# Paired loads for the first two heads, a second staging tile, and float32r preparation turns in an attention kernel

## What was changed

Heads 0 and 1 are loaded as one transfer each of q, k and v (256 B per row instead of 128 B), and W after the loads of head 2. The second preparation unit of head 1 is copied to `parts[0]` instead of `stage`, so that it does not wait for the first unit's DMAs. In steps 0 to 3 ScalarE makes all eight copies; in steps 3 and 5 of every eight, where the preparations of heads 3 and up now fall, VectorE makes one copy. The turns of the parts use float32r operands and an identity of that type. W is transposed in step 15 through a unit of `score_ps`, and VectorE copies it. VectorE makes mask 13 in place of GpSimd.

```diff
-    PREP_STEPS = {1: (0, 1), 2: (11, 12)}
-    PREP_STEPS.update({h: (FIRST_STEP[h] - NB + 2, FIRST_STEP[h] - NB + 4) for h in range(3, HEADS)})
+    PREP_STEPS = {1: (0, 1), 2: (11, 13)}
+    PREP_STEPS.update({h: (FIRST_STEP[h] - NB + 3, FIRST_STEP[h] - NB + 5) for h in range(3, HEADS)})
+    W_STEP = 15
     PREPS = {k: (h, i) for h, ks in PREP_STEPS.items() for i, k in enumerate(ks)}
...
             u.append(("prep", k))
+        if k == W_STEP:
+            u.append(("w", k))
         u += [("qk", k + 2, 0), ("qk", k + 2, 1)]
...
-    DVE_UNITS = [(6, 7), (5, 6, 7), (6, 7), (6, 7), (5, 7), (5, 6, 7), (5, 6), (1, 6, 7)]
+    DVE_UNITS = [(6, 7), (5, 6, 7), (6, 7), (6,), (5, 7), (6,), (5, 6), (1, 6, 7)]
...
+    SCARCE = 4
     def by_dve(s, u):
-        return u in DVE_UNITS[s % len(DVE_UNITS)]
+        return s >= SCARCE and u in DVE_UNITS[s % len(DVE_UNITS)]
...
             pt = sb0("pt", [P, NT, QB])
-            raw = [[sb0(f"raw_{n}{b}", [P, NT, HD]) for n in "qkv"] for b in range(2)]
+            raw_pair = [sb0(f"raw_{n}", [P, NT, 2, HD]) for n in "qkv"]
+            raw = [[t[:, :, b, :] for t in raw_pair] for b in range(2)]
             stage = sb0("stage", [P, CH], F32R)
...
             w_raw = sb0("w_raw", [P, KT, D])
+            ident_r = sb0("ident_r", [P, P], F32R)
             with ExitStack() as masking:
...
         x_landed, w_landed = sem("x_landed"), sem("w_landed")
-        wt_turned, wt_copied = sem("wt_turned"), sem("wt_copied")
         x_added, stats_made, aggregated = sem("x_added"), sem("stats_made"), sem("aggregated")
...
-        DVE_MASKS = tuple(range(8)) + (NT - 1,)
-        POOL_MASKS = tuple(range(8, NT - 1))
+        DVE_MASKS = tuple(range(8)) + (NT - 3, NT - 1)
+        POOL_MASKS = tuple(t for t in range(8, NT) if t not in DVE_MASKS)
         QUARTERS = 4
...
+        def landed(sems, h):
...
+            return (sems[0], 16 * (h // 2 + 1)) if h % 2 == 0 or h == 1 else (sems[1], 16 * (h // 2))
...
+        def staging(h, i):
...
+            return parts[0][:].rearrange("p a r d -> p (a r d)") if (h, i) == (1, 1) else stage[:]
...
         def stand(engine, passed):
...
         def _(sp):
+            def load_pair(n, src, landed):
...
+                sp.dma_start(raw_pair[n][:].rearrange("p t b d -> p t (b d)"), src[:, :, 0:2 * HD]).then_inc(landed, 16)
...
             def load_q(h):
-                sp.dma_start(raw[h % 2][0][:], xt_dram[:, :, head_cols(h)]).then_inc(q_in[h % 2], 16)
+                sp.dma_start(raw[h % 2][0], xt_dram[:, :, head_cols(h)]).then_inc(q_in[h % 2], 16)
             def load_k(h):
-                sp.dma_start(raw[h % 2][1][:], kt_dram[:, :, head_cols(h)]).then_inc(k_in[h % 2], 16)
+                sp.dma_start(raw[h % 2][1], kt_dram[:, :, head_cols(h)]).then_inc(k_in[h % 2], 16)
...
                     sp.wait_ge(pv_done, (LAST_STEP[h - 2] + 1) * PVG)
-                sp.dma_start(raw[h % 2][2][:], vt_dram[:, :, head_cols(h)]).then_inc(v_in[h % 2], 16)
+                sp.dma_start(raw[h % 2][2], vt_dram[:, :, head_cols(h)]).then_inc(v_in[h % 2], 16)
...
                         sp.dma_start(dst[g * HD:(g + 1) * HD, i * CH:(i + 1) * CH].bitcast(F32),
-                                     stage[r * HD:(r + 1) * HD, :].bitcast(F32)).then_inc(replicated, 16)
+                                     staging(h, i)[r * HD:(r + 1) * HD, :].bitcast(F32)).then_inc(replicated, 16)
...
-            load_q(0)
+            load_pair(0, xt_dram, q_in[0])
             load_adj(0)
             load_adj(1)
-            load_qk(1)
-            sp.dma_start(w_raw[:], W.rearrange("(t p) d -> p t d", p=P)).then_inc(w_landed, 16)
             load_adj(2)
             load_adj(3)
-            load_v(0)
-            load_adj(4)
-            load_adj(5)
-            load_v(1)
-            load_adj(6)
-            load_adj(7)
+            load_pair(2, vt_dram, v_in[0])
+            for t in range(4, 8):
+                load_adj(t)
             replicate(1, 0)
+            replicate(1, 1)
             load_adj(8)
             load_adj(9)
-            replicate(1, 1)
             load_qk(2)
+            sp.dma_start(w_raw[:], W.rearrange("(t p) d -> p t d", p=P)).then_inc(w_landed, 16)
             for t in range(10, NT):
...
                 b = h % 2
-                pool.wait_ge(q_in[b], 16 * (h // 2 + 1))
-                pool.wait_ge(k_in[b], 16 * (h // 2 + 1))
+                pool.wait_ge(*landed(q_in, h))
+                pool.wait_ge(*landed(k_in, h))
                 for i in range(2):
...
             pool.wait_ge(const_made, 1)
+            nc.gpsimd.tensor_copy(ident_r[:], ident[:]).then_inc(const_made, 1)
             nc.gpsimd.memset(sum_cols[:], 0.0).then_inc(const_step, 1)
...
                 make_mask(t)
+            pool.wait_ge(replicated, 256)
             split(2)
...
                 for t in range(8):
-                    mm = pe.transpose(banks[t // 4][:, (t % 4) * P:(t % 4 + 1) * P],
-                                      dst[:, t, :, :].bitcast(F32).rearrange("p a b -> p (a b)"), ident[:])
+                    mm = pe.transpose(banks[t // 4][:, (t % 4) * P:(t % 4 + 1) * P].bitcast(F32R),
+                                      dst[:, t, :, :].rearrange("p a b -> p (a b)"), ident_r[:])
                 mm.then_inc(first_filled, 1)
...
                 for t in range(8):
-                    mm = pe.transpose(score_ps[:, slot, t * P:(t + 1) * P],
-                                      parts[i][:, t, :, :].bitcast(F32).rearrange("p a b -> p (a b)"), ident[:])
+                    mm = pe.transpose(score_ps[:, slot, t * P:(t + 1) * P].bitcast(F32R),
+                                      parts[i][:, t, :, :].rearrange("p a b -> p (a b)"), ident_r[:])
+                mm.then_inc(unit_filled, 1)
...
+            def turn_w(slot, n):
...
+                take_unit(n)
+                pe.wait_ge(w_landed, 16)
+                for it in range(KT):
+                    for ot in range(KT):
+                        mm = pe.transpose(score_ps[:, slot, it * D + ot * P:it * D + (ot + 1) * P],
+                                          w_raw[:, ot, it * P:(it + 1) * P], ident[:])
                 mm.then_inc(unit_filled, 1)
...
                         pe.wait_ge(dve_copied, dves(ps, pu))
-                elif u == 2:
-                    pe.wait_ge(wt_copied, 1)
-                else:
+                elif u < 2:
                     pe.wait_ge(far_q, u + 1)
...
                         prep(i, *unit("prep", k), (h - 1) * 4 + i * 2 + 2)
+                    if k == W_STEP:
+                        turn_w(*unit("w", k))
...
                 if g == 0 and s == FIRST_STEP[head_of(s)]:
-                    pe.wait_ge(v_in[b], 16 * (head_of(s) // 2 + 1))
+                    pe.wait_ge(*landed(v_in, head_of(s)))
                 for q in range(4):
...
-            pe.wait_ge(const_made, 5)
+            pe.wait_ge(const_made, 6)
             for i in range(WARM):
...
             turn_first(3, turn_banks)
...
-            pe.wait_ge(w_landed, 16)
-            for it in range(KT):
-                for ot in range(KT):
-                    mm = pe.transpose(turn_ps[2][:, it * D + ot * P:it * D + (ot + 1) * P],
-                                      w_raw[:, ot, it * P:(it + 1) * P], ident[:])
-            mm.then_inc(wt_turned, 1)
             for s, c in ((0, 2), (0, 3), (1, 0), (1, 1)):
...
-            nc.scalar.dma_start(raw[0][1][:], kt_dram[:, :, head_cols(0)]).then_inc(k_in[0], 16)
+            nc.scalar.dma_start(raw_pair[1][:].rearrange("p t b d -> p t (b d)"), kt_dram[:, :, 0:2 * HD]).then_inc(k_in[0], 16)
             nc.scalar.preload_act_table_set("natural_log_exp_and_others")
...
             take_first()
-            act.wait_ge(wt_turned, 1)
-            nc.scalar.copy(wt[:].rearrange("p a b -> p (a b)"), turn_ps[2][:]).then_inc(wt_copied, 1)
             for i in range(QT):
...
                 if c == 0:
-                    act.wait_ge(const_made, 5)
+                    act.wait_ge(const_made, 6)
                 nc.scalar.activation(rstd[:, c * CT:(c + 1) * CT], mean_var[:, c * CT:(c + 1) * CT, 1], ACT.Ln,
...
                     dve.wait_ge(first_filled, 3)
-                else:
+                elif h > 1:
                     dve.wait_ge(replicated, (h - 1) * 256 + i * 128)
-                nc.vector.tensor_copy(stage[:], score_ps[:, slot, :]).then_inc(unit_emptied, 1)
+                nc.vector.tensor_copy(staging(h, i), score_ps[:, slot, :]).then_inc(unit_emptied, 1)
...
+            def take_w(slot, n):
+                dve.wait_ge(unit_filled, n + 1)
+                nc.vector.tensor_copy(wt[:].rearrange("p a b -> p (a b)"), score_ps[:, slot, 0:KT * D]).then_inc(unit_emptied, 1)
...
                         prep(k)
+                    elif kind == "P" and k == W_STEP:
+                        take_w(*unit("w", k))
                     elif kind == "C" and by_dve(k, i):
...
```

## What the kernel has to compute

```python
def _L0_gnn_ref(x1, x2, v, adj):              # HEAD_SIZE = 8, N = 2048
    q = x1.reshape(n, HEAD_SIZE, -1).transpose(1, 0, 2) * SCALE
    k = x2.reshape(n, HEAD_SIZE, -1).transpose(1, 0, 2)
    vv = v.reshape(n, HEAD_SIZE, -1).transpose(1, 0, 2)
    scores = jnp.einsum('hnd,hmd->hnm', q, k)
    scores = jnp.where(adj > 0, scores, NEG_FILL)
    attn = jax.nn.softmax(scores, axis=-1)
    out = jnp.einsum('hnm,hmd->hnd', attn, vv)
    return out.transpose(1, 0, 2).reshape(n, -1)

def _L1_gnn_ref(h, adj, W):
    Wh = h @ W.T
    norms = jnp.linalg.norm(Wh, axis=1, keepdims=True)
    sim = Wh @ Wh.T / (norms * norms.T + EPS)
    mask = (adj > 0) | jnp.eye(N, dtype=bool)
    alpha = jax.nn.softmax(jnp.where(mask, sim, -jnp.inf), axis=1)
    return alpha @ Wh

x = _layernorm(x + _L0_gnn_ref(x, L0_gnn_x2, L0_gnn_v, adj), axis=-1)
x = _layernorm(x + _L1_gnn_ref(x, adj, L1_gnn_W), axis=-1)
```

## The kernel as it stood

| | |
|---|---|
| time, median of 3 runs | 754.91 us (754.89 to 755.13) |
| profiled execution: its time, its span | 753.16 us, 751.4 us |
| granted TensorE clock, mean | 0.986 |
| busy: TensorE, VectorE, ScalarE, GpSimd | 712.1, 623.6, 565.8, 166.0 us |
| DMA | 60.03 MB, 85,264 of 97,372 packets under 512 B |
| VectorE copy of a unit to `pt` (L1106) | 98.6 us in 152, 684 ns each |

### Its profile

The page is one execution under the profiler, slowest core; times in us unless marked ns, Lnnn a source line. Parts: engine busy times, 40 slices in busy tenths (PEclk is TensorE's granted clock), DMA queues, the critical chain, the costliest instruction groups (busy, mean ns, idle before and its releaser), DMA issues. The chain is left out here.

```text
span 751.4 us, 16204 instructions
## 1 busy us (share of the span) xinstructions
PE 712.1 (95%) x6120; PEld 568.6 (76%) x6120; DVE 623.6 (83%) x1091; ACT 565.8 (75%) x860; POOL 166.0 (22%) x203
## 2 busy tenths in 40 slices
PE   6879999999999999999999999999876999999995
PEld 5647777777778778778778777777644899999985
DVE  4978898999899898898988989998745768868777
ACT  4759998898899889889988988998749755634121
POOL 3029991101100100110010000013383222222221
PEclk9899999999999999999999999999999899999999
DMA  9993427601340270253034022466300000000001
GB/s 264 306 227 114 144 82 176 120 16 43 84 129 15 58 197 15 58 152 60 2 80 147 15 57 58 110 118 139 85 0 1 1 1 1 1 29 1 29 1 57
DMA packets 97372, 60.03 MB, mean 80 GB/s; under 512 B 85264, under 2 KB 89616, under 8 KB 95248
## 3 DMA queue, kind: packets, MB, share of 16 engines
q1 hardware_dynamic: 95232, 58.73, 30.8%
q10 hardware_dynamic: 2064, 0.26, 0.3%
HBM read 25.43 MB, written 10.49 MB: 48 GB/s over the span
## 5 line engine op out<-in xcount | busy, mean ns | idle before, releaser
L645 PE MATMUL turn_ps<-ident,prob 128*128 128x128 f32 x2048 | 260.8, 273 | 0.1
L884 ACT ACTIVATE prob<-prob,neg_max 128x2048 f32<-128x2048 f32 x128 | 257.7, 2021 | 0.8 <-DVE neg_max L1079 0.8
L645 PEld LDWEIGHTS turn_ps<-ident,prob 128*128 128x128 f32 x2048 | 237.0, 141 | 26.6 <-issue 0.8
L892 ACT COPY pt<-turn_ps 128x512 f32<-128x512 f32 x360 | 194.0, 604 | 64.5 <-PE turn_ps L645 63.2
L625 PE MATMUL score_ps<-k_hl,q_hl 128*128 128x512 f32 x512 | 185.7, 445 | 12.3 <-DVE neg_max L1079 5.9
L1079 DVE CUSTOM_DVE_ANT_0 prob<-score_ps,mask,neg_max 128x1024 f32<-128x1024 f32 x128 | 164.3, 1284 | 32.0 <-PE score_ps L625 18.4
L1079 DVE CUSTOM_DVE_ANT_0 prob<-score_ps,mask 128x1024 f32<-128x1024 f32 x128 | 155.7, 1216 | 2.5 <-PE score_ps L625 2.2
L693 PE MATMUL o_ps<-pt,raw_v 128*32 128x256 f32 x2048 | 125.7, 386 | 0.3 <-DVE pt L1106 0.3
L625 PEld LDWEIGHTS score_ps<-k_hl,q_hl 128*128 128x128 f32 x512 | 77.6, 191 | 46.5 <-DVE neg_max L1079 34.1
L1106 DVE COPY pt<-turn_ps 128x512 f32<-128x512 f32 x152 | 98.6, 684 | 16.0 <-PE turn_ps L645 13.2
L693 PEld LDWEIGHTS o_ps<-pt,raw_v 128*32 128x32 f32 x2048 | 60.4, 110 | 57.4 <-issue 25.3
(11 more groups left out here) (124 smaller groups left out, 569.7 us busy)
## 6 DMA issues: line engine op xcount, KB each, us to landing
adj_in<-in_adj SPq DMA_DIRECT2D x12, 1024.0 KB, 6.4
mask_kept<-mask SPq DMA_DIRECT2D x16, 512.0 KB, 5.1
q_hl<-stage SPq DMA_DIRECT2D x56, 128.0 KB, 2.3
k_hl<-stage SPq DMA_DIRECT2D x56, 128.0 KB, 2.4
attn<-in_adj SPq DMA_DIRECT2D x4, 1024.0 KB, 9.3
raw_q<-in_x SPq DMA_DIRECT2D x8, 256.0 KB, 6.3
raw_v<-in_v SPq DMA_DIRECT2D x8, 256.0 KB, 3.3
x_raw<-in_x SPq DMA_DIRECT2D x1, 2048.0 KB, 9.7
```

The costliest lines, as they stand in the source:

```text
L645: mm = pe.transpose(turn_ps[bank_of(s, u)][:, j * P:(j + 1) * P], prob[:, (s % 2) * QT + i, (g * TG + j) * P:(g * TG + j + 1) * P], ident[:])
L884: nc.scalar.activation(prob[:, slot, :], prob[:, slot, :], ACT.Exp, bias=neg_max[:, r, 1:2], scale=-1.0, accum_out=row_sum[:, r:r + 1]).th ...
L892: nc.scalar.copy(pt[:, g * TG:(g + 1) * TG, i * P:(i + 1) * P], turn_ps[bank_of(s, u)][:].rearrange("p (a b) -> p a b", a=TG)).then_inc(ac ...
```

## Measured

Run time went down by 0.93%.

The changed kernel took 747.38 us (median of 4 runs, 745.67 to 748.12), against 754.90 us before (4 runs). The ratio is 0.9907, with a 95% interval of 0.9886 to 0.9928. The profiled execution after has a span of 745.5 us, so the two profiles shown differ by 5.9 us of the 7.5 us between the medians.

What follows compares the result with a forecast made beforehand. TensorE was taken as the limit only after the first 60 us, where waits held it and VectorE back. Terms -2.2 - 4.7 - 1.8 - 0.7 - 1.4 + 1.5 = -9.3 us, 8.7 kept: 746.2 us, range 742.0 to 751.0.

Steps and rivals of the forecast that it cites:

- the second staging tile: Second step: VectorE's wait until the single staging tile has been sent out would go, taking away 4.7 us.
- strongest counter-case: Early steps: doubled first loads and masks' transfers on full DMA engines only move gaps; about 757 us, slower given 0.04.
- The paired loads' price at the start: Start: first q and k loads carry twice the bytes on fully busy DMA engines; perhaps 1.5 us later.
- W: Moving W to step 15 takes VectorE's 2.2 us wait off the start; transposes and copy return in a step with room.
- The clock: 40 to 50 us: granted clock was 0.83; without the gap perhaps 0.7 us comes back.
- ScalarE's copies: Three early steps: all eight copies on ScalarE save 0.6 us each, 1.8 us in all.
- The float32r turns: 14 x 8 transposes in float32r: 0.1 us saved a group, 1.4 us.
- Mask 13: The mask of tile 13 was called off the path, with no term in the sum.
- the shifted preparations: Preparations moved to other steps were called off the path, with no term in the sum.

## Afterwards

### Why the total was right and its largest term was credited to the wrong part

The forecast was 746.2 us (742.0 to 751.0), against a measured 747.38 us. The total is right in part by luck: one large effect stood under another part's name, and terms that were too large, too small or missing offset each other.

**The main cause is the paired loads, not the second staging tile.** The forecast put 4.7 us on the second tile, from the wait of VectorE for the DMAs that empty the first one. That wait was real, but its reason was read one step short: it lasted because those DMAs stood behind other transfers on DMA engines that were full (share 1.04 from 30 to 40 us before the change, 0.54 after it). Loading heads 0 and 1 in pairs moves the same q, k and v in 256 B pieces, with half the packets: 7,294 instead of 13,542 packets in the first 30 us, and 9.69 instead of 8.32 MB arrived. The eight DMAs of the first unit then land before the tile is wanted: the four that send k out took a median of 6.5 us from issue to landing before the change and 2.4 us after it, 2.3 us with pairs alone and 6.7 us with single loads put back. Pairing also moves head 1's q, k and v ahead in the queues; how much of this is the size of the packets and how much their place was not separated.

- With one tile put back, the changed kernel took 746.71 us, as fast as with two, and VectorE did not wait.
- With the pairs undone as well, it took 752.23 us, VectorE waited 4.9 us again, and step 1 took 14.3 instead of 9.1 us.
- With pairs alone put into the kernel before, it took 750.23 us against 753.32 us, and the wait was gone.
- With the second tile alone put into the kernel before, it took 756.86 us against 753.87 us: step 1 lost its gap and step 2 got one, a wait of TensorE of 3.4 us for the replicated parts of head 1.

The forecast had named that last outcome, that gaps only move on full DMA engines, as its strongest counter-case, at about 757 us. It describes the tile alone; in the whole change the same DMA engines were relieved. Whether the second tile would have helped with single loads in the new order of transfers, where the second unit no longer stands behind adjacency rows 8 and 9, was not run. The Trainium skill, on the page DMA: Bandwidth & Descriptors, section Why small descriptors are slow (HBM only), says that each packet carries a fixed overhead whatever its size. This case agrees: the mean rate in the first 30 us rose from 277 to 323 GB/s as the packets were halved (321 GB/s with pairs alone), at a DMA share that was no higher.

**The paired loads' price at the start was about right.** Forecast: 1.5 us later. Measured: ScalarE could start on the first k at 7.83 instead of 5.90 us, and with pairs alone step 1 began 1.72 us later. The size is loose: with single loads put back into the changed kernel ScalarE started on k at 7.32 us and step 1 began 1.14 us earlier (29.45 against 30.59 us).

**W.** The forecast took 2.2 us off the start for moving W and let its transposes and copy come back in a step with room. Both halves failed. With pairs alone and W in its early place, TensorE did not idle for W either. Step 1 then began at 31.76 us, against 30.99 in the changed kernel; of these 0.77 us the turns and the copies account for 0.25 and 0.13 when undone, which leaves an estimate of 0.4 us for W's place, no more than two kernels that are alike up to there differ (30.99 and 30.59 us). And step 15 had no room: TensorE spends 0.60 us on the transposes of W and then waits 0.74 us for VectorE, which copies W there. All five kernels that transpose W in step 15 took 8.84 to 8.86 us in it; the three that transpose it at the start took 7.52 us. Beside the pairs, moving W thus cost some 0.9 us by this estimate. What it would be worth with single loads was not tried alone.

**The clock.** The forecast gave back 0.7 us for it. Before, TensorE idled 4.3 us, and the multiplication by v right after it took 3.49 us; after the change it took 1.93 us, which is 1.56 us from that one piece of work. The granted clock from 40 to 50 us went from 0.83 to 1.00: before, it was 0.50 (1.2 GHz, the lower of its two levels) from 45 to 48 us, just after TensorE had idled until 44.21 us, and 1.00 (2.4 GHz) from 49 us on. With the gap brought back by single loads the mean was 0.66. The fall from 20 to 30 us stays (0.79 before, 0.73 after).

**ScalarE's copies** were forecast at 1.8 us and are worth 2.0 us by the start of step 5 when undone: 1.2 and 1.4 us in steps 1 and 2, of which 0.7 us are given back in step 4, where the forecast had 0.6 us in each of three steps. The medians (749.25 against 747.38 us) say 1.9 us, the ratios to before 1.4 us, with overlapping intervals.

**The float32r turns** were forecast at 1.4 us (0.1 us a group). Undone, they cost 2.9 us. A group of eight takes 0.89 instead of 1.04 us, 2.2 us over fourteen groups by the busy times (14.6 less 12.4 us), and TensorE has next to no idle time there to hide it (busy 99.75 of 100 us from 300 to 400 us). From step 11 on the kernel took 425.14 us without them and 421.98 to 423.19 us in the four kernels with them, 2.0 to 3.2 us less. The term was too small by half because nothing in the profile before showed a transpose of this type. The first 0.3 us of it lies ahead of step 5.

**Mask 13 was called off the path, and it is on it.** In steps 9 and 10, where VectorE makes masks 13 and 15, the kernel takes 18.13 instead of 16.45 us. All five profiled kernels with mask 13 on VectorE, the change itself among them, took 17.30 to 18.13 us there; the three with it on GpSimd (before, pairs alone, tile alone) took 16.45 or 16.46 us. So the two steps last 0.85 to 1.68 us longer. The five share other parts of the change, and no run moved mask 13 alone. The earlier start is not the reason: with single loads and one tile the changed kernel reached step 9 at 101.05 us (before: 101.91) and still took 17.30 us there. In the changed kernel the two masks lasted 1.55 and 1.73 us, where with one staging tile they lasted 1.22 us each and the two steps 17.35 us. The two instructions of the changed kernel:

```profile
99.47 1.55 DVE L1104 TENSOR_SCALAR mask<-adj_in 128x2048 bf16<-128x2048 int32 x1
...
108.07 1.73 DVE L1104 TENSOR_SCALAR mask<-adj_in 128x2048 bf16<-128x2048 int32 x1
```

GpSimd was busy beside both (9.65 of the 10 us from 100 to 110 us). It was busy beside the masks of 1.22 us as well, and there its own instruction was the longer one: with one staging tile, a GpSimd instruction that began at 107.02 us, 0.04 us after VectorE's mask, took 1.45 us, where the one before it on the other operand took 0.40. The Trainium skill, on the page SBUF — State Buffer, section Terms, says that VectorE and GpSimd share a pair of ports that one of them holds for a whole instruction while the other waits; that now one and now the other engine takes longer agrees with that, but no run here took GpSimd's work away. Whether mask 13 would be better on GpSimd is open as well: GpSimd starts its masks at 51.1 us as before (51.0 us), while the steps that need them come 5 us earlier. That was not tried.

**The account.** By the profiled pair: 5.67 us won by step 5, where undoing the copies costs 2.0 us and undoing the turns 0.3 us, and pairs alone give 3.0 us; then 0.2 us lost in steps 5 to 8, 1.7 us lost in steps 9 and 10, and 2.2 us won from step 11 on. That makes 5.9 us; the medians differ by 7.5 us, and the single profiles do not show where the other 1.6 us lie. The 2.2 us from step 11 on are themselves a sum: 2.0 to 3.2 us from the turns, 1.3 us lost to W in step 15, and 1.2 us won in steps 60 and 62 together (in all five kernels with the new division of the copies, and in none of the other three), for which the forecast had no term; what the shifted preparations cost or give is not separated. The parts do not add up exactly: undoing the pairs in the changed kernel costs 5.5 us (752.23 less 746.71), while adding them alone to the kernel before gives 3.1 us. These differences carry about a microsecond of doubt, for the two kernels of the first were timed in sessions in which the kernel before took 753.32 and 753.87 us; by the ratios to before they are 6.8 and 2.5 us.

### What to carry to other kernels

A wait for a buffer whose release is a DMA has two cures, another buffer or a faster DMA, and the wait row doesn't tell which is needed: look at the DMA share and at what stands ahead in the queue while the wait lasts. Here the DMA engines were full, another buffer only sent the wait on to the next reader, and the loads ahead, in half as many packets, removed it altogether. Work that is moved out of a crowded stage, or called off the path, has a price where it goes: here 1.3 us for W in step 15 and, as far as the compared kernels tell, 0.85 us or more for mask 13 in steps 9 and 10. Look for the wait behind it in the step that takes it in.

### What the runs showed of the hardware that was not expected

A float32r transpose against a float32r identity is quicker than the float32 one of the same 128x128 values: 0.89 against 1.04 us for eight. And a second buffer alone made a kernel slower, 756.86 against 753.87 us, with the order of the transfers unchanged and no instruction added but one wait of GpSimd.
